# Cross-attention layers: weight copies in two halves, and the place of a head's normalisation in a step

## The chip, the cores and the metric

One Trainium2 chip, eight cores, each with two of the sixteen sequences (batch items) and all the weights. The time is device microseconds of the slowest core for one execution of the whole program.

## The reference, cut to what matters

Three blocks run one after the other on `x` (16 x 128 x 256) with the context `ctx` (same shape): a self-attention over 16 heads with a layer norm, two cross-attention layers with layer norm and residual, and an MLP. The change lies in the two cross layers:

```python
def cross(h, ctx):                      # h: layer norm of x
    q = (h @ wq + bq) in 16 heads of 128
    k = (ctx @ wk + bk) in heads, with one more row bias_k
    v = (ctx @ wv + bv) in heads, with one more row bias_v
    weights = softmax(q @ k.T / sqrt(128))      # 128 x 129 for each head and item
    return (weights @ v) over the heads @ wo + bo
x = x + cross(norm1(x), ctx)
x = x + cross(norm2(x), ctx)
```

## The kernel before, in words

The kernel is written engine by engine, each with its own list of instructions and semaphores between them; the order on an engine is the order in which the code emits it, and each engine carries its list out strictly in that order.

**Weights.** They come in pieces of 128 x 1024 numbers, one transfer each, into a ring of four buffers `raw` (in `load`, on the SyncE queue; a transfer waits until both subtractions of the piece four places back are done). Matrix products are made in three passes with a high part (rounded to the fast format) and a low part of each operand, `three_pass`, L146 to L148. So each piece is split (function `split` on three engines): ScalarE copies it to the high part (L481, all 1024 columns), then VectorE subtracts the high part from columns 0 to 447 (L694) and GpSimd from columns 448 to 1023 (L417), which gives the low part. Both subtractions wait for ScalarE's copy, by the counter `split_hi_act`. `SPLIT_CROSS` says in which step of which layer a piece is split. A piece `qo` serves the queries of two heads and their part of the output product; in both layers one is split in each odd step from 1 to 13 (and 15 in the first). The second layer also splits the MLP's pieces in steps 6, 8, 10 and 12, so that from step 5 to 13 each step has one; the first has other pieces in steps 2, 14, 16, 18 and 19.

**Steps.** A cross layer has 20 steps (16 heads, and four to run out). In step `h` several heads are under way at once. TensorE turns the weights of head h-3 (L1039, transposes), makes the scores of head h-1 (L1129), projects the query of head h, in the first and last steps also a part of keys or values, adds the output product of head h-5 and multiplies the weights of head h-3 with the values (L1048).

ScalarE, in a step: copies the attention output of head h-4 with its bias (`av_hi`, L626), computes the exponentials of head h-1 with their sums (L632, one instruction for each of two items, each with a short read of the accumulator), copies the projected query of head h (L515), and then copies the high part of the piece of step h+1 (`split`).

VectorE, in a step: copies the turned weights of head h-3 out of PSUM (L875), takes the row maxima of head h-1 (L878), makes the low half of head h-4's output (`weighted_low`, L769), normalises a head (`head_norm`: a reciprocal of the sums L777 and a multiply for each of two items, L781) and subtracts the low part of the step's piece (`split`, L694). `head_norm` takes head h-2, whose exponentials were made a step before. In the last four steps it stands at the start.

The semaphores that tie this together: exponentials wait for the maxima, maxima for the scores, scores for the copied query of their head and for the exponentials two heads back (the PSUM bank), transposes for the normalised head, the query projection for both low parts of its piece, the value product for the copied turned weights.

In the trace the small tiles of the cross layers (queries, weights before and after the transposes) are called `v_sb`, as they lie in the self-attention's value buffer; `q0h` are the layer norm's two parts, `bank` is any PSUM bank, `short` and `long` are the two rings of split pieces (`long` for the `qo` pieces).

Of the kernel before, what the change touches and what calls it, by code (L numbers as in the profile page):

```python
# [34 lines left out]
H = 16  # L35
# [3 lines left out]
PIECE = 1024  # L39
# [31 lines left out]
HELD = ("wo0", "qo")  # L71
SHORT = [x for x in PIECES if x[0] not in HELD]
LONG = [x for x in PIECES if x[0] in HELD]
RAW_SLOTS, SHORT_SLOTS, LONG_SLOTS = 4, 5, 4
WARM_UPS, WARM_NORM, WARM_TRANSPOSED = 9, 9, 5
HI_ACT = 1024
# [3 lines left out]
def columns(piece, count=PIECE):  # L80

    return count // 2 if piece in HALVES else count
# [74 lines left out]
def build(nc, d, out):  # L157
    with ExitStack() as ctx:
# [107 lines left out]
        def raw_of(piece):  # L266
            return raw[NUMBER[piece] % RAW_SLOTS]
# [52 lines left out]
        def half_of(tile, u):  # L320

            return tile[:, B * P * (u % 2):B * P * (u % 2) + B * P]
# [8 lines left out]
        def weighted(u):  # L331
            return head_bank(u)[:, B * P:2 * B * P]
# [68 lines left out]
        @block.gpsimd  # L401
        def _(pool):
            pool.memset(eps[:], EPS).then_inc(const, 1)
            pool.memset(mean_w[:], 1.0 / P).then_inc(const, 1)
            pool.memset(ones[:], 1.0).then_inc(const, 1)

            def split(piece):

                if LO_DVE == PIECE:
                    return  # L410
                hi, lo = hi_lo(piece)
                cut = slice(columns(piece, LO_DVE), columns(piece))
                if HI_ACT > LO_DVE:
                    pool.wait_ge(split_hi_act, NUMBER[piece] + 1)
                if HI_ACT < PIECE:
                    pool.wait_ge(split_hi_dve, NUMBER[piece] + 1)
                pool.tensor_tensor(lo[:, cut], raw_of(piece)[:, cut], hi[:, cut].bitcast(F32), ALU.subtract).then_inc(split_lo_pool, 1)  # L417

            def add_bias(n):

                pool.wait_ge(out_bias_in, 16 * B * (n + 1))
                pool.wait_ge(xn_ready, B * (n + 1))

                pool.wait_ge(hT_lo_ready, KT * (n + 1))
                pool.tensor_tensor(flat(X[:]), flat(X[:]), flat(out_bias[:]), ALU.add).then_inc(bias_added, 1)

            def bias_k(ly):

                if ly:
                    pool.wait_ge(s_done, H * ly)  # L430
                for b in range(B):
                    pool.tensor_copy(k_sb[:, :, b, P:P + 1], param(ly, BIAS_K).rearrange("p (h o) -> p h o", o=1)).then_inc(bias_k_ready, 1)

            for piece in SPLIT_AHEAD:
                split(piece)
            for s in range(UNITS):
                p, b = divmod(s, 2)
                for piece in SPLIT_SELF.get(s, []):
                    split(piece)

                pool.wait_ge(rec0_done, 2 * s + 2)

                pool.wait_ge(normA_done, s + 1)
                factor = rsum[1][:, b, :].rearrange("p (i o) -> p i o", o=1).to_broadcast([P, 2, L])
                pool.tensor_tensor(probs[1][b][:], probs[1][b][:], factor, ALU.mult).then_inc(normB_done, 1)  # L445
                if s == SHIFT_STEP - 2:
                    pool.wait_ge(shift_rows_in, 32)
                    pool.tensor_tensor(shift_diff, shift_rows, shift_off, ALU.subtract).then_inc(shift_ready, 1)
                if s == 4:
                    bias_k(0)  # L450
            for piece in SPLIT_BRIDGE:
                split(piece)
            add_bias(0)
            for ly in range(LAYERS):
                for h in range(STEPS):
                    for piece in SPLIT_CROSS[ly].get(h, []):
                        split(piece)
                if ly == 0:
                    bias_k(1)
                    for piece in SPLIT_BETWEEN:  # L460
                        split(piece)
                add_bias(ly + 1)

        @block.scalar
        def _(act):
# [8 lines left out]
            def split(piece):  # L474

                i = NUMBER[piece]
                act.wait_ge(raw_in[i % RAW_SLOTS], 16 * (i // RAW_SLOTS + 1))
                wait_slot(act, piece)
                hi, _ = hi_lo(piece)
                cut = slice(0, columns(piece, HI_ACT))  # L480
                act.activation(hi[:, cut], raw_of(piece)[:, cut], ACT.Copy).then_inc(split_hi_act, 1)  # L481

            def evac(job):
# [136 lines left out]
            for ly in range(LAYERS):  # L620
                for h in range(STEPS):
                    if (u := unit(ly, h - 4)) is not None:
                        act.wait_ge(av_done, u + 1)

                        wait(act, o_done, u - 1)
                        act.activation(half_of(av_hi, u), weighted(u), ACT.Identity, bias=param(ly, BIAS_V, h - 4, 1)).then_inc(av_hi_ready, 1)  # L626
                    if (u := unit(ly, h - 1)) is not None:
                        act.wait_ge(max_done, u + 1)

                        wait(act, t_done, u - 2)  # L630
                        for b in range(B):
                            ins = act.activation(cp[u % 3][:, b, :], SB[u % 2][:, 256 * b:256 * b + P + 1], ACT.Exp,  # L632
                                                 bias=c_nmax[:, u % 3, b:b + 1], accum_out=c_sums[:, u % 3, b:b + 1])
                        ins.then_inc(exp_done, 1)
                    jobs = cross_jobs(ly, h)
                    if h < H:
                        evac(jobs[0])
                    if h == 0:
                        load_table(ACT.Exp)
                    for job in jobs[1:] if h < H else []:  # L640
                        evac(job)

                    for piece in SPLIT_CROSS[ly].get(h + 1, []):
                        split(piece)
                    for job in jobs if h >= H else []:
                        evac(job)
                    if ly == 0 and h in NEXT_SHIFT:

                        half = NEXT_SHIFT.index(h)
                        act.wait_ge(v_ready, H // 4 * (half + 1))  # L650
                        load_shift(act, 1, half)

                load_table(ACT.Sqrt)
                evac_next = iter(job for job in (BETWEEN if ly == 0 else []) if job[0] == "K")
                norm_std(ly + 1)
                if ly == 0:
                    evac(next(evac_next))
                    split(SPLIT_BETWEEN[0])
                scale_offset(ly + 1)
                if ly == 0:  # L660
                    evac(next(evac_next))
                    split(SPLIT_BETWEEN[1])
                for job in evac_next:
                    evac(job)
                if ly == LAYERS - 1:
                    load_table(ACT.Gelu)
# [14 lines left out]
        def _(dve):  # L681
            def split(piece):

                i, (hi, lo) = NUMBER[piece], hi_lo(piece)
                if HI_ACT < PIECE:
                    dve.wait_ge(raw_in[i % RAW_SLOTS], 16 * (i // RAW_SLOTS + 1))
                    wait_slot(dve, piece)
                    cut = slice(columns(piece, HI_ACT), columns(piece))
                    dve.tensor_copy(hi[:, cut], raw_of(piece)[:, cut]).then_inc(split_hi_dve, 1)
                    if HI_ACT < LO_DVE:  # L690
                        dve.wait_ge(split_hi_dve, i + 1)
                dve.wait_ge(split_hi_act, i + 1)
                cut = slice(0, columns(piece, LO_DVE))
                dve.tensor_tensor(lo[:, cut], raw_of(piece)[:, cut], hi[:, cut].bitcast(F32), ALU.subtract).then_inc(split_lo_dve, 1)  # L694

# [75 lines left out]

            def head_norm(ly, h):

                if (u := unit(ly, h - 2)) is not None:
                    i = u % 3
                    dve.wait_ge(exp_done, u + 1)
                    dve.reciprocal(c_rsum[:, i, :], c_sums[:, i, :]).then_inc(rec_done, 1)  # L777
# [87 lines left out]

            for ly in range(LAYERS):
                for h in range(STEPS):
                    if h >= H:

                        head_norm(ly, h)  # L870
                    if (u := unit(ly, h - 3)) is not None:
                        dve.wait_ge(t_done, u + 1)

# [4 lines left out]
                        dve.tensor_reduce(c_nmax[:, u % 3, :], SB[u % 2][:].rearrange("p (b t) -> p b t", b=B)[:, :, 0:P + 1], AX_X,  # L878
                                          ALU.max, negate=True).then_inc(max_done, 1)
                    weighted_low(ly, h)  # L880
                    if h < H:
                        head_norm(ly, h)
                    for piece in SPLIT_CROSS[ly].get(h, []):
                        split(piece)
                    for job in cross_jobs(ly, h):
                        if job[0] == "V":
                            evac(job)
# [380 lines left out]
```

## Time and profile before

| | |
|---|---|
| median of 3 runs | 259.12 us (258.92 to 259.54) |
| the profiled execution: its own time | 259.95 us |
| the profiled execution: span of the slowest core | 258.2 us (cores 256.1 to 258.2) |
| TensorE busy | 246.9 us, 96% |
| VectorE busy | 187.7 us, 73% |
| ScalarE busy | 188.8 us, 73% |
| GpSimd busy | 97.0 us, 38% |
| first cross layer, first query projection to last output product | 124.6 to 180.7 us |
| second cross layer, the same | 188.6 to 239.4 us |

The span runs from the first to the last instruction of the slowest core; the execution's time also has what lies around it. Busy time counts instructions from start to end, also when a part of that is a wait for a port. TensorE's granted clock is 1.00 (full speed) in the stretches from 142 to 168 us and from 207 to 227 us. A timeline row gives the start, the length, the engine, the line in the kernel, the operation and the tiles; where two instructions of one line follow each other, one row stands for both.

### The profile page before, as it was taken

The numbers are of one execution on the slowest core, as the hardware profiler recorded it, in microseconds if no ns is written. First come the engines' busy times: TensorE is split into PE (matmuls) and PEld (weight loads), VectorE is DVE, ScalarE is ACT, GpSimd is POOL, SyncE is SP. The second block draws the span as 40 slices with busy tenths as digits, with TensorE's granted clock in tenths as the row PEclk, the third lists the DMA queues.
The fourth block names the chain that finished last, engine by engine and source line by source line (L and its number), as shares of the span: only waits on it lengthen the run. The fifth ranks groups of instructions, "written<-read, shape, count | busy, mean of one in ns | idle before, by whom it ended". The sixth has DMA issues, their size and how long they took to land.

```text
span 258.2 us, 5740 instructions; the slowest of 8 cores (256.1 to 258.2 us)
## 1 busy us (share of the span) xinstructions
PE 246.9 (96%) x1966; PEld 220.3 (85%) x1966; DVE 187.7 (73%) x449; ACT 188.8 (73%) x493; POOL 97.0 (38%) x82
## 2 busy tenths in 40 slices
PE   6769999999999999999999999999999999999895
PEld 6658977887788878789989999999999999998895
DVE  1456886869577987558766887995957899986631
ACT  5359986879576896665887778976678899965490
POOL 1374564243142635423572222534266255510010
PEclk9979999999999999999999999999999999999999
DMA  6977244732201224162583533345354356700001
GB/s 161 272 204 225 102 140 119 109 89 81 84 17 68 81 86 161 18 230 81 124 260 107 165 110 136 102 167 146 119 165 135 112 178 183 91 3 0 3 1 41
DMA packets 10076, 30.18 MB, mean 117 GB/s; under 512 B 1120, under 2 KB 2880, under 8 KB 10048
## 3 DMA queue, kind: packets, MB, share of 16 engines
q1 hardware_dynamic: 9616, 28.25, 37.4%
q10 hardware_dynamic: 432, 1.57, 2.4%
q8 instruction: 16, 0.26, 0.4%
q14 instruction: 12, 0.10, 0.1%
HBM read 29.54 MB, written 0.28 MB: 115 GB/s over the span
## 4 chain that ended last, share of the span: by engine, by line
PE 69%; DVE 11%; ACT 8%; issue 6%; DMA 3%; SPq 1%; POOL 1%; ACTq 0%
PE bank L146 15%; PE bank L148 12%; PE bank L147 12%; PE bank L1003 6%; PE bank L973 6%; PE bank L988 5%; PE bank L1129 3%; DMA raw<-in_w 3%; PE bank L1048 2%; PE bank L1039 2%; ACT v_sb L632 2%; ACT av_hi L626 2%; DVE av_lo L769 2%; DVE v_sb L781 1%; ACT long_hi L481 1%
## 5 line engine op out<-in xcount | busy, mean ns | idle before, releaser
L417 POOL TENSOR_TENSOR short_lo<-raw,short_hi 128x576 fp32r<-128x576 f32 (+1 forms) x34 | 48.4, 1425 | 59.5 <-ACT short_hi L481 57.3
L417 POOL TENSOR_TENSOR long_lo<-raw,long_hi 128x576 fp32r<-128x576 f32 x17 | 25.6, 1508 | 36.3 <-ACT long_hi L481 36.0
L481 ACT ACTIVATE short_hi<-raw 128x1024 fp32r<-128x1024 f32 (+1 forms) x34 | 34.4, 1011 | 3.9 <-DMA raw<-in_w_halves 2.6
L632 ACT ACTIVATE v_sb<-bank,c_nmax 128x129 f32<-128x129 f32 x64 | 23.0, 366 | 13.5 <-DVE c_nmax L878 13.2
L694 DVE TENSOR_TENSOR short_lo<-raw,short_hi 128x448 fp32r<-128x448 f32 (+1 forms) x34 | 27.8, 817 | 5.0 <-ACT short_hi L481 5.0
L445 POOL TENSOR_TENSOR pB<-pB,rsumB 128x512 f32<-128x512 f32 x16 | 17.0, 1061 | 34.7 <-DVE pA L818 34.7
L805 DVE TENSOR_REDUCE nmaxA<-bank 128x2 f32<-128x512 f32 x16 | 11.0, 688 | 15.3 <-PE bank L973 15.2
L781 DVE TENSOR_SCALAR v_sb<-v_sb,c_rsum 128x128 f32<-128x128 f32 x64 | 21.2, 372 | 1.1
L573 ACT ACTIVATE pA<-bank,nmaxA 128x256 f32<-128x256 f32 x32 | 14.9, 470 | 9.4 <-DVE nmaxA L805 9.2
L146 PE MATMUL bank<-q0h,long_hi 128*128 128x256 f32 x64 | 20.5, 321 | 0.6 <-DVE v_sb L719 0.4
L1129 PE MATMUL bank<-k_sb,v_sb 128*128 128x129 f32 x128 | 19.8, 277 | 0.1
L1048 PE MATMUL bank<-v_sb 128*128 128x128 f32 x128 | 19.5, 274 | 0.0
L146 PE MATMUL bank<-c_lo,short_hi 128*128 128x256 f32 x64 | 19.3, 302 | 0.1
L508 ACT ACTIVATE k_sb<-bank,small 128x256 f32<-128x256 f32 x32 | 13.4, 475 | 7.7 <-PE bank L148 7.6
L146 PE MATMUL bank<-short_lo,c_hi 128*128 128x256 f32 x64 | 18.4, 288 | 0.3 <-ACT k_sb L508 0.3
L146 PE MATMUL bank<-long_lo,av_hi 128*128 128x256 f32 x64 | 18.4, 288 | 0.2 <-DVE av_lo L769 0.2
L626 ACT ACTIVATE av_hi<-bank,small 128x256 fp32r<-128x256 f32 x32 | 15.3, 478 | 4.3 <-PE bank L1048 4.3
L769 DVE SCALAR_TENSOR_TENSOR av_lo<-bank,small,av_hi 128x256 fp32r<-128x256 f32 x32 | 15.3, 479 | 4.0 <-ACT av_hi L626 3.6
L481 ACT ACTIVATE long_hi<-raw 128x1024 fp32r<-128x1024 f32 x17 | 18.0, 1062 | 0.0
L147 PE MATMUL bank<-c_hi,short_lo 128*128 128x256 f32 x64 | 18.0, 281 | 0.0
L147 PE MATMUL bank<-q0h,long_lo 128*128 128x256 f32 x64 | 18.0, 281 | 0.0
L148 PE MATMUL bank<-q0h,long_hi 128*128 128x256 f32 x64 | 18.0, 281 | 0.0
(162 smaller groups left out, 866.2 us busy)
## 6 DMA issues: line engine op xcount, KB each, us to landing
raw<-in_w SPq DMA_DIRECT2D x47, 512.0 KB, 3.5
raw<-in_w_halves SPq DMA_DIRECT2D x4, 256.0 KB, 5.0
v_sb<-shift_dram ACTq DMA_DIRECT2D x2, 512.0 KB, 4.7
u_raw<-in_out_biases SPq DMA_DIRECT2D x6, 128.0 KB, 7.7
shift<-shift_dram SPq DMA_DIRECT2D x1, 512.0 KB, 7.1
shift<-shift_dram ACTq DMA_DIRECT2D x1, 512.0 KB, 5.5
X<-in_x SPq DMA_DIRECT2D x1, 256.0 KB, 3.9
u_raw<-in_u SPq DMA_DIRECT2D x1, 256.0 KB, 4.1
```

The costliest lines, as they stand in the source:

```text
L146: pe.matmul(out, w_hi, m_lo, start=start, stop=False, skip_group_check=skip)
L147: pe.matmul(out, w_lo, m_hi, start=False, stop=False, skip_group_check=skip)
L148: return pe.matmul(out, w_hi, m_hi, start=False, stop=stop, skip_group_check=skip)
L417: pool.tensor_tensor(lo[:, cut], raw_of(piece)[:, cut], hi[:, cut].bitcast(F32), ALU.subtract).then_inc(split_lo_pool, 1)
L481: act.activation(hi[:, cut], raw_of(piece)[:, cut], ACT.Copy).then_inc(split_hi_act, 1)
L626: act.activation(half_of(av_hi, u), weighted(u), ACT.Identity, bias=param(ly, BIAS_V, h - 4, 1)).then_inc(av_hi_ready, 1)
L632: ins = act.activation(cp[u % 3][:, b, :], SB[u % 2][:, 256 * b:256 * b + P + 1], ACT.Exp, bias=c_nmax[:, u % 3, b:b + 1], accum_out=c_sum ...
L694: dve.tensor_tensor(lo[:, cut], raw_of(piece)[:, cut], hi[:, cut].bitcast(F32), ALU.subtract).then_inc(split_lo_dve, 1)
L769: dve.scalar_tensor_tensor(half_of(av_lo, u), weighted(u), param(ly, BIAS_V, h - 4, 1), half_of(av_hi, u).bitcast(F32), ALU.add, ALU.subtr ...
L781: ins = dve.tensor_scalar(row, row, c_rsum[:, i, b:b + 1], None, ALU.mult)
L1048: ins = pe.matmul(weighted(u)[:, P * b:P * b + P], v_sb[:, b, P * (h - 3):P * (h - 3) + P], cpT[u % 2][:, b, :], start=True, stop=True)
L1129: ins = pe.matmul(SB[u % 2][:, 256 * b:256 * b + P + 1], q_sb[u % 2][:, b, :], k_sb[:, h - 1, b, :], start=True, stop=True)
```

## The change

A new function `split_half` on ScalarE copies columns 0 to 511 or 512 to 1023 of a piece. For all pieces of `SPLIT_CROSS` it takes the place of `split`: the first half stands where the whole copy stood, at the end of step h-1, the second in step h, behind the bias copy of an output and ahead of the exponentials. The counter `split_hi_act` now goes up by 2 for each piece. VectorE, which needs only columns 0 to 447, waits for the first half; GpSimd waits for both.

`head_norm` on VectorE takes head h-1 in place of h-2, and stands behind the piece's subtraction, in all steps.

In the diff the first piece is of the tables, the second of GpSimd's `split`, the next three of ScalarE, the rest of VectorE:

```diff
+HALVED = in_steps(SPLIT_CROSS[0], STEPS) + in_steps(SPLIT_CROSS[1], STEPS)
...
-                    pool.wait_ge(split_hi_act, NUMBER[piece] + 1)
+                    pool.wait_ge(split_hi_act, 2 * NUMBER[piece] + 2)
...
+            def split_half(piece, half):
+
+                i = NUMBER[piece]
+                if half == 0:
+                    act.wait_ge(raw_in[i % RAW_SLOTS], 16 * (i // RAW_SLOTS + 1))
+                    wait_slot(act, piece)
+                hi, _ = hi_lo(piece)
+                cut = slice(PIECE // 2 * half, PIECE // 2 * (half + 1))
                 act.activation(hi[:, cut], raw_of(piece)[:, cut], ACT.Copy).then_inc(split_hi_act, 1)
...
                         act.activation(half_of(av_hi, u), weighted(u), ACT.Identity, bias=param(ly, BIAS_V, h - 4, 1)).then_inc(av_hi_ready, 1)
+                    for piece in SPLIT_CROSS[ly].get(h, []):
+                        split_half(piece, 1)
...
                     for piece in SPLIT_CROSS[ly].get(h + 1, []):
-                        split(piece)
+                        split_half(piece, 0)
...
-                dve.wait_ge(split_hi_act, i + 1)
+                dve.wait_ge(split_hi_act, 2 * i + (1 if piece in HALVED else 2))
...
             def head_norm(ly, h):
 
-                if (u := unit(ly, h - 2)) is not None:
+                if (u := unit(ly, h - 1)) is not None:
...
                 for h in range(STEPS):
-                    if h >= H:
-
-                        head_norm(ly, h)
...
                     weighted_low(ly, h)
-                    if h < H:
-                        head_norm(ly, h)
                     for piece in SPLIT_CROSS[ly].get(h, []):
                         split(piece)
+                    head_norm(ly, h)
```

VectorE in steps 5 and 6 of the second cross layer, before (L875 copy, L878 maxima, L769 low half, L777 and L781 normalise, L694 weight subtraction):

```order
L875 COPY v_sb<-bank 128x256
L878 TENSOR_REDUCE c_nmax<-bank 128x2
L769 SCALAR_TENSOR_TENSOR av_lo<-bank,small,av_hi 128x256
L777 RECIPROCAL c_rsum<-c_sums 128x2
L781 TENSOR_SCALAR v_sb<-v_sb,c_rsum 128x128 x2
L694 TENSOR_TENSOR long_lo<-raw,long_hi 128x448
L875 COPY v_sb<-bank 128x256
L878 TENSOR_REDUCE c_nmax<-bank 128x2
L769 SCALAR_TENSOR_TENSOR av_lo<-bank,small,av_hi 128x256
L777 RECIPROCAL c_rsum<-c_sums 128x2
L781 TENSOR_SCALAR v_sb<-v_sb,c_rsum 128x128 x2
L694 TENSOR_TENSOR short_lo<-raw,short_hi 128x448
```

and now (the same lines, moved on by a few numbers: L885, L888, L782, L790 and L794, L707):

```order
L885 COPY v_sb<-bank 128x256
L888 TENSOR_REDUCE c_nmax<-bank 128x2
L782 SCALAR_TENSOR_TENSOR av_lo<-bank,small,av_hi 128x256
L707 TENSOR_TENSOR long_lo<-raw,long_hi 128x448
L790 RECIPROCAL c_rsum<-c_sums 128x2
L794 TENSOR_SCALAR v_sb<-v_sb,c_rsum 128x128 x2
L885 COPY v_sb<-bank 128x256
L888 TENSOR_REDUCE c_nmax<-bank 128x2
L782 SCALAR_TENSOR_TENSOR av_lo<-bank,small,av_hi 128x256
L707 TENSOR_TENSOR short_lo<-raw,short_hi 128x448
L790 RECIPROCAL c_rsum<-c_sums 128x2
L794 TENSOR_SCALAR v_sb<-v_sb,c_rsum 128x128 x2
```

The reciprocal and the multiplies went behind the weight subtraction, and the head that they normalise is the one after.

ScalarE in the same layer, from the bias copy of step 4 to that of step 6, before (L626 bias copy, L632 exponentials, L515 query, L481 high part of a piece):

```order
L626 ACTIVATE av_hi<-bank,small 128x256
L632 ACTIVATE v_sb,c_sums<-bank,c_nmax 128x129 x2
L515 ACTIVATE v_sb<-bank,small 128x256
L481 ACTIVATE long_hi<-raw 128x1024
L626 ACTIVATE av_hi<-bank,small 128x256
L632 ACTIVATE v_sb,c_sums<-bank,c_nmax 128x129 x2
L515 ACTIVATE v_sb<-bank,small 128x256
L481 ACTIVATE short_hi<-raw 128x1024
L626 ACTIVATE av_hi<-bank,small 128x256
```

and now (L637, L645, L526, L492), to the second half behind the bias copy of step 6:

```order
L637 ACTIVATE av_hi<-bank,small 128x256
L645 ACTIVATE v_sb,c_sums<-bank,c_nmax 128x129 x2
L526 ACTIVATE v_sb<-bank,small 128x256
L492 ACTIVATE long_hi<-raw 128x512
L637 ACTIVATE av_hi<-bank,small 128x256
L492 ACTIVATE long_hi<-raw 128x512
L645 ACTIVATE v_sb,c_sums<-bank,c_nmax 128x129 x2
L526 ACTIVATE v_sb<-bank,small 128x256
L492 ACTIVATE short_hi<-raw 128x512
L637 ACTIVATE av_hi<-bank,small 128x256
L492 ACTIVATE short_hi<-raw 128x512
```

Each copy of 1024 columns became two of 512, with a bias copy between them.

## Rows read from the trace of the kernel before

**Rows 1.** The page, part 1: busy time, share of the span, instructions, by engine.
```profile
PE 246.9 (96%) x1966; PEld 220.3 (85%) x1966; DVE 187.7 (73%) x449; ACT 188.8 (73%) x493; POOL 97.0 (38%) x82
```

**Rows 2.** Timeline, TensorE, cross layers: start us, us, engine, line, operation, tiles, count.
```profile
146.54 0.60 PE L1048 MATMUL bank<-v_sb 128*128 128x128 f32 x4
147.26 0.44 PE L1039 MATMUL bank<-small,v_sb 128*128 128x128 f32 x2
...
149.39 0.60 PE L1048 MATMUL bank<-v_sb 128*128 128x128 f32 x4
149.84 0.38 PE L1039 MATMUL bank<-small,v_sb 128*128 128x128 f32 x2
...
168.67 0.44 PE L1039 MATMUL bank<-small,v_sb 128*128 128x128 f32 x2
...
208.57 0.44 PE L1039 MATMUL bank<-small,v_sb 128*128 128x128 f32 x2
...
224.62 0.44 PE L1039 MATMUL bank<-small,v_sb 128*128 128x128 f32 x2
```

**Rows 3.** Timeline, second cross layer, 214 to 217, VectorE and GpSimd.
```profile
214.67 1.43 POOL L417 TENSOR_TENSOR long_lo<-raw,long_hi 128x576 fp32r<-128x576 f32 x1 [1.09 <-ACT long_hi L481]
...
214.39 0.43 DVE L875 COPY v_sb<-bank 128x256 f32<-128x256 f32 x1
214.84 0.43 DVE L878 TENSOR_REDUCE c_nmax<-bank 128x2 f32<-128x258 f32 x1
215.18 0.48 DVE L769 SCALAR_TENSOR_TENSOR av_lo<-bank,small,av_hi 128x256 fp32r<-128x256 f32 x1
215.57 0.16 DVE L777 RECIPROCAL c_rsum<-c_sums 128x2 f32<-128x2 f32 x1
215.77 0.61 DVE L781 TENSOR_SCALAR v_sb<-v_sb,c_rsum 128x128 f32<-128x128 f32 x2
216.30 0.61 DVE L694 TENSOR_TENSOR long_lo<-raw,long_hi 128x448 fp32r<-128x448 f32 x1
```

**Rows 4.** Timeline, VectorE and GpSimd, two places where weight subtractions meet.
```profile
128.56 0.63 DVE L694 TENSOR_TENSOR long_lo<-raw,long_hi 128x448 fp32r<-128x448 f32 x1 [0.55 <-ACT long_hi L481]
...
128.61 1.85 POOL L417 TENSOR_TENSOR long_lo<-raw,long_hi 128x576 fp32r<-128x576 f32 x1 [1.76 <-ACT long_hi L481]
...
187.45 1.43 POOL L417 TENSOR_TENSOR short_lo<-raw,short_hi 128x576 fp32r<-128x576 f32 x1 [1.59 <-ACT short_hi L481]
...
187.85 1.50 DVE L694 TENSOR_TENSOR short_lo<-raw,short_hi 128x448 fp32r<-128x448 f32 x1
```

**Rows 5.** Timeline, second cross layer, 213 to 216, ScalarE.
```profile
213.18 0.47 ACT L515 ACTIVATE v_sb<-bank,small 128x256 f32<-128x256 f32 x1
213.53 1.06 ACT L481 ACTIVATE long_hi<-raw 128x1024 fp32r<-128x1024 f32 x1
214.48 0.48 ACT L626 ACTIVATE av_hi<-bank,small 128x256 fp32r<-128x256 f32 x1
215.30 0.37 ACT L632 ACTIVATE v_sb<-bank,c_nmax 128x129 f32<-128x129 f32 x1 [0.34 <-DVE c_nmax L878]
...
216.00 0.47 ACT L515 ACTIVATE v_sb<-bank,small 128x256 f32<-128x256 f32 x1
```

**Rows 6.** Timeline, start of the kernel, ScalarE: a copy of half a piece.
```profile
9.73 0.63 ACT L481 ACTIVATE short_hi<-raw 128x512 fp32r<-128x512 f32 x1 [1.32 <-DMA raw<-in_w_halves]
10.27 0.58 ACT L497 ACTIVATE k0h<-bank 128x512 fp32r<-128x512 f32 x1
```

**Rows 7.** Timeline, first cross layer, step 1: ScalarE, TensorE, VectorE.
```profile
129.12 0.47 ACT L515 ACTIVATE v_sb<-bank,small 128x256 f32<-128x256 f32 x1
...
129.64 0.71 PE L1129 MATMUL bank<-k_sb,v_sb 128*128 128x129 f32 x4
...
130.39 0.43 DVE L878 TENSOR_REDUCE c_nmax<-bank 128x2 f32<-128x258 f32 x1 [1.21 <-PE bank L1129]
```

More of the change, by code:

```diff
@@ L480, in split @@
                 cut = slice(0, columns(piece, HI_ACT))
+                act.activation(hi[:, cut], raw_of(piece)[:, cut], ACT.Copy).then_inc(split_hi_act, 2)
+            def split_half(piece, half):
[5 more added lines that the diff above has]
+                cut = slice(PIECE // 2 * half, PIECE // 2 * (half + 1))
                 act.activation(hi[:, cut], raw_of(piece)[:, cut], ACT.Copy).then_inc(split_hi_act, 1)
```

## The prediction

> **What bounds the kernel now.** I read the page first: over the whole span TensorE is busy 96%, VectorE and ScalarE 73% each and GpSimd 38% [rows 1]. The share is an average, so I went to the timeline of TensorE in the two cross layers, where the change lies. The mark to look for is the gap between the value product (L1048) and the next head's transposes (L1039): 0.45 us when nothing is late (149.39 to 149.84), but 0.72 us at 146.54 to 147.26 [rows 2]. The longer gap comes once in two steps: five times in the first layer, from 147.26 to 168.67, so (168.67 - 147.26) / 4 = 5.35 us for a pair of steps; four times in the second, from 208.57 to 224.62, so 16.05 / 3 = 5.35 us again. The gaps cost 0.27 us each.
>
> What is late is the normalised head. In the VectorE timeline GpSimd's subtraction runs from 214.67 to 216.10, the two normalising multiplies (L781) begin at 215.77, and the next VectorE instruction starts at 216.30 [rows 3]. So the second multiply ends 0.20 us after GpSimd ends; the first had to wait for it. Two other collisions say that this is mutual [rows 4]: a VectorE weight subtraction that began at 187.85 inside a GpSimd one (187.45 to 188.88) took 1.50 us instead of 0.61 and ended 0.47 us after GpSimd; and GpSimd's at 128.61, 0.05 us behind VectorE's, took 1.85 us instead of 1.43. VectorE instructions that read PSUM (copy, maximum, the low half of the head's output) show no such wait. **The weight subtractions of both engines and the normalising multiplies go one after the other, whichever starts first.**
>
> **The change, part by part.**
>
> *Halves on ScalarE.* A whole piece holds ScalarE 0.95 us (213.53 to 214.48) [rows 5]. A 512-column copy lasts 0.63 us and frees the engine after 0.54 (9.73 to 10.27) [rows 6]. Two cost 2 x 0.54 - 0.95 = 0.13 us more per piece. From step 4 on, the bias copy of a head's output (L626) stands between them; in steps 1 to 3 of a layer the halves follow each other and only the 0.13 remains. What matters more is that GpSimd waits for the second half, which stands behind the bias copy.
>
> The Trainium skill's page "VectorE: DVE Perf Modes", section "The TRN2 errata — SBUF-src ops pay a fixed extra latency per instruction", counts 224 cycles plus one per column at 1.2 GHz for a ScalarE copy, so by it two halves would cost an estimated 0.19 us over the whole piece; 0.06 us more in each of eight pairs would make the forecast below 264.4. I keep the spacings of the rows.
>
> *Order on VectorE.* A step was: copy, maximum, low half, normalise the head of the step before, weight subtraction. It is now: copy, maximum, low half, weight subtraction, normalise the head whose exponentials belong to this very step. No instruction is added. The added waits are two. The normalisation waits for exponentials that wait for this step's maximum: 0.46 us from maximum to exponentials (214.84 to 215.30) and 0.70 for these (215.30 to 216.00) [rows 3, 5]. Behind the normalisation on VectorE stands the next step's copy, behind that the next maximum. And the VectorE weight subtraction, which used to come after GpSimd's, now comes before the normalisation: one of the two, split or multiplies, meets GpSimd's 1.43 us in every step with a piece.
>
> *What is late next.* The transposes get their head almost a step earlier, so the 0.27 us goes. The query projection of a step is evacuated by ScalarE behind the exponentials, and the next scores need it; ScalarE then does half a piece, the bias copy and the other half, and only then does GpSimd start. That closes a loop from one GpSimd subtraction to the one two steps on:
>
> GpSimd end to end of the VectorE subtraction 0.47 [rows 4]; reciprocal 0.20 and the two multiplies 2 x 0.20; copy 0.45 (214.39 to 214.84); maximum to exponentials 0.46; exponentials 0.70; query 0.35 (213.18 to 213.53); half 0.54; bias copy 0.35, as the query's, which is of the same size; second half 0.63; 0.08 until GpSimd starts (213.53 + 1.06 to 214.67); GpSimd 1.43 [rows 3 to 6]. **Sum 6.06 us for two steps, 0.71 over the 5.35 of now.** This is the loop when GpSimd is ready before VectorE's subtraction.
>
> When VectorE's subtraction is first, GpSimd waits 1.85 - 1.43 = 0.42 us for it and the multiplies wait for GpSimd: 0.20 + 0.45 + 0.46 + 0.70 + 0.35 + 0.54 + 0.35 + 0.63 + 0.08 + 0.42 + 1.43 = **5.61 us, 0.26 over now.**
>
> Row 128.61 shows GpSimd let in 0.42 us later, before VectorE's 0.63 us were over. By the Trainium skill ("SBUF — State Buffer", section "SBUF: two separate sides") the shared ports are held for the whole instruction; then the second loop would be 0.16 us longer, and with two such pairs the forecast 264.2. The row decides, and I keep 0.42.
>
> *Which comes first.* After the query copy starts at q, GpSimd is ready at q + 0.35 + 0.54 + 0.35 + 0.63 + 0.08 = q + 1.95. In a step where the scores wait for that query copy, VectorE's subtraction is ready at q + 0.52 (129.12 to 129.64) + 0.75 (to 130.39) + 0.34 (214.84 to 215.18) + 0.39 (215.18 to 215.57) = q + 2.00 [rows 3, 5, 7]. GpSimd leads by 0.05 us, less than these readings tell apart. In the first layer, where only odd steps have a piece, I therefore give half the pairs to each loop. In the second every step from 5 to 13 has one, VectorE comes to its copy later still because the step before held a subtraction too, and GpSimd leads clearly: in the first loop VectorE gets to its next subtraction 0.47 + 0.60 + 0.45 + 0.34 + 0.39 = 2.25 us after a GpSimd end, GpSimd starts again 6.06 / 2 - 1.43 = 1.60 after it. All four pairs take 0.71 there.
>
> *Sum.* Four pairs in each layer (steps 7 to 15; steps 5 to 13): 4 x (0.71 + 0.26) / 2 + 4 x 0.71 = 1.9 + 2.8 = **+4.8 us**. A weight transfer starts when a piece's subtractions are done, about a step later now; the ring of four buffers leaves it more than a step, so I count nothing; without that cover each late piece would cost what ScalarE then waits. The profiled execution of 259.95 us (span 258.2, the rest lies outside it) would become 264.7; it stood 0.83 above the median of 259.12, which becomes **263.9 us**.
>
> **The rivals.**
>
> *VectorE's subtraction first in all pairs.* 8 x 0.26 = +2.1, 261.2 us; in the second layer alone +1.0, 260.2. For it: the lead is 0.05 us in the first layer. Against: the dense second layer. Chance 0.20.
>
> *Faster: TensorE without gaps.* VectorE needs only 0.45 + 0.34 + 0.39 + 0.61 + 0.20 + 0.40 = 2.39 us per step when it never waits for GpSimd, under the (5.35 - 0.27) / 2 = 2.54 that a pair without the gap leaves. If its subtraction starts 0.42 us or more before GpSimd is ready, the hold drops out, the second loop falls to 5.19 and below 5.35, and the pairs go to between 5.19 and 5.35 - 0.27 = 5.08. Nine gaps then give back 1.4 to 2.4 us: about 257.2. For it: the normalisation leaves the path between two transposes, and ScalarE's bias copy no longer stands behind a whole piece. Against: rows 3 and 4, and q + 2.00 against q + 1.95. Chance 0.12.
>
> *Nothing moves.* The loop ends within a few hundredths of 5.35, because gap and new wait are of like size, or because the halves change the order only from step 4 on and the early steps give back what the later ones lose: 259.1. Chance 0.06.
>
> *Forecast*, the first loop in the second layer and a mixture up to the first loop everywhere in the first: chance 0.62.
>
> **How the numbers follow.** The upper end is the first loop in ten pairs (one more in each layer): +7.1, 266.2. The lower end is the second loop in the second layer alone, 260.2. Outside remain the faster case, no change and the odd mishap, under 0.2 together. A measurement of this kernel tells about 0.2% (0.5 us) from no change. Slower by more: 0.62 + 0.20 = 0.82; within: 0.06; faster: 0.12.
>
> **What would show it.** In TensorE's timeline of the changed kernel the 0.72 us before the transposes in the cross layers should be gone, with new waits before the scores (for the query copy) and before the query projection (for a weight subtraction), and pairs of about 6.06 us in the second layer and 5.6 to 6.1 in the first. In VectorE's, a weight subtraction of about 1.5 us that ends 0.47 us after GpSimd, or multiplies ending 0.20 us after it. ScalarE should show two rows of 0.63 us per piece with the bias copy between. I am wrong if VectorE's subtraction and GpSimd's overlap without either growing, if the pairs stay at or under 5.35, or if the time moves outside the two cross layers.

## The result, and the profile after

The change makes the kernel slower: 263.56 us median (262.9 to 263.79, 4 runs) against 259.33 us (258.92 to 260.13, 4 runs) for the kernel before beside it, a ratio of 1.0155 with a 95% interval of 1.0123 to 1.0187. That is +4.2 us where +4.8 was forecast. A few executions of some kernels fell into a slower state (279 to 287 us); they are left out of every median and ratio below.

The profile page of the changed kernel, parts 1 and 4: busy time of the engines, the chain that ended last by engine, and its lines.

```profile
PE 250.3 (96%) x1966; PEld 221.9 (85%) x1966; DVE 195.0 (75%) x449; ACT 191.2 (73%) x518; POOL 96.2 (37%) x82
...
PE 65%; DVE 21%; ACT 5%; issue 5%; DMA 2%; SPq 0%; DVEq 0%; ACTq 0%
PE bank L147 14%; PE bank L149 12%; PE bank L148 12%; PE bank L1012 6%; DVE long_lo L707 6%; PE bank L982 6%; PE bank L997 5%; PE bank L1138 3%; DVE av_lo L782 2%; DVE short_lo L707 2%; DMA u_raw<-in_u 2%; DVE c_nmax L888 2%; PE bank L1057 2%; DVE v_sb L794 2%; DVE v_sb L885 2%
```

Against [rows 1], VectorE's busy time grew from 187.7 to 195.0 us, although it does the same instructions (x449). In sum its weight subtractions of 448 columns take 50.2 us where they took 35.1, and the normalising multiplies 17.1 where they took 21.2: the growth is waiting inside the subtractions. VectorE's weight subtraction (L707) is now a sizeable item of the chain.

TensorE's timeline, the rows that answer to [rows 2]: value product (L1057), transposes (L1048), scores (L1138), first product of the query projection.

```profile
149.00 0.38 PE L1048 MATMUL bank<-small,v_sb 128*128 128x128 f32 x2
...
151.45 0.60 PE L1057 MATMUL bank<-v_sb 128*128 128x128 f32 x4
151.90 0.38 PE L1048 MATMUL bank<-small,v_sb 128*128 128x128 f32 x2
152.11 0.61 PE L1138 MATMUL bank<-k_sb,v_sb 128*128 128x129 f32 x4
152.89 0.38 PE L147 MATMUL bank<-q0h,long_hi 128*128 128x256 f32 x1 [0.16 <-DVE long_lo L707]
...
154.41 0.60 PE L1057 MATMUL bank<-v_sb 128*128 128x128 f32 x4
154.85 0.38 PE L1048 MATMUL bank<-small,v_sb 128*128 128x128 f32 x2
155.36 0.71 PE L1138 MATMUL bank<-k_sb,v_sb 128*128 128x129 f32 x4
...
166.55 0.38 PE L1048 MATMUL bank<-small,v_sb 128*128 128x128 f32 x2
...
212.30 0.38 PE L1048 MATMUL bank<-small,v_sb 128*128 128x128 f32 x2
...
235.71 0.38 PE L1048 MATMUL bank<-small,v_sb 128*128 128x128 f32 x2
```

The gap ahead of the transposes is gone in both kinds of step (151.45 to 151.90, 154.41 to 154.85: 0.45 and 0.44 us). Two new waits took its place. The scores start 0.51 us after the transposes in one step of a pair (154.85 to 155.36), 0.21 in the other: over the whole span TensorE's weight loads for the scores stood idle 5.3 us for the copied query (`v_sb L526`), where it was 0.3 before. And the query projection waits for VectorE's subtraction (`long_lo L707`). A pair of steps takes (166.55 - 149.00) / 3 = 5.85 us in the first layer and (235.71 - 212.30) / 4 = 5.85 us in the second, where 5.35 stood.

How long the two layers took, from the start of the first query projection to the start of the last output product, in each profiled execution:

| kernel | first layer, us | second layer, us | both |
|---|---|---|---|
| before | 180.39 - 124.60 = 55.79 | 239.13 - 188.59 = 50.54 | 106.33 |
| changed | 181.00 - 123.39 = 57.61 | 242.58 - 189.19 = 53.39 | 111.00 |

So +1.82 and +2.85, together +4.67 us, and all of it lies in the cross layers: the stretch between them takes 8.20 us before and 8.19 after. The span grew by less, 258.2 to 261.6, because the slowest core of this execution came to the first layer 1.2 us earlier than the core of the other page did.

Why 5.85: the first layer's loop in three timelines, GpSimd, VectorE and ScalarE.

```profile
150.94 1.42 POOL L418 TENSOR_TENSOR long_lo<-raw,long_hi 128x576 fp32r<-128x576 f32 x1 [4.44 <-ACT long_hi L492]
...
150.99 1.84 DVE L707 TENSOR_TENSOR long_lo<-raw,long_hi 128x448 fp32r<-128x448 f32 x1
152.76 0.15 DVE L790 RECIPROCAL c_rsum<-c_sums 128x2 f32<-128x2 f32 x1
152.94 0.48 DVE L794 TENSOR_SCALAR v_sb<-v_sb,c_rsum 128x128 f32<-128x128 f32 x2
153.34 0.42 DVE L885 COPY v_sb<-bank 128x256 f32<-128x256 f32 x1
153.68 0.42 DVE L888 TENSOR_REDUCE c_nmax<-bank 128x2 f32<-128x258 f32 x1
...
154.13 0.37 ACT L645 ACTIVATE v_sb<-bank,c_nmax 128x129 f32<-128x129 f32 x1 [1.55 <-DVE c_nmax L888]
...
154.83 0.47 ACT L526 ACTIVATE v_sb<-bank,small 128x256 f32<-128x256 f32 x1
155.19 0.64 ACT L492 ACTIVATE long_hi<-raw 128x512 fp32r<-128x512 f32 x1
155.71 0.48 ACT L637 ACTIVATE av_hi<-bank,small 128x256 fp32r<-128x256 f32 x1
156.07 0.64 ACT L492 ACTIVATE long_hi<-raw 128x512 fp32r<-128x512 f32 x1
...
156.79 1.42 POOL L418 TENSOR_TENSOR long_lo<-raw,long_hi 128x576 fp32r<-128x576 f32 x1 [4.44 <-ACT long_hi L492]
...
156.84 1.84 DVE L707 TENSOR_TENSOR long_lo<-raw,long_hi 128x448 fp32r<-128x448 f32 x1
```

GpSimd starts 0.05 us ahead of VectorE's subtraction (150.94 and 150.99, again 156.79 and 156.84). VectorE's then takes 1.84 us instead of 0.61 and ends 0.47 us after GpSimd. From GpSimd's end at 152.36 the way goes: reciprocal at 152.76, multiplies 152.94, copy 153.34, maximum 153.68, exponentials 154.13, query 154.83, first half 155.19, bias copy 155.71, second half 156.07 to 156.71, GpSimd 156.79 to 158.21. That closes the loop in 158.21 - 152.36 = 5.85 us. The query projection needs the low parts of both engines; it starts at 152.89, behind VectorE's end (152.83) and not behind GpSimd's (152.36), so it is the lengthened subtraction that it waits for. In the second layer, GpSimd and VectorE:

```profile
214.06 1.42 POOL L418 TENSOR_TENSOR short_lo<-raw,short_hi 128x576 fp32r<-128x576 f32 x1 [1.31 <-ACT short_hi L492]
217.19 1.42 POOL L418 TENSOR_TENSOR long_lo<-raw,long_hi 128x576 fp32r<-128x576 f32 x1 [1.72 <-ACT long_hi L492]
...
214.80 1.16 DVE L707 TENSOR_TENSOR short_lo<-raw,short_hi 128x448 fp32r<-128x448 f32 x1
217.53 1.57 DVE L707 TENSOR_TENSOR long_lo<-raw,long_hi 128x448 fp32r<-128x448 f32 x1
```

Here GpSimd leads by 0.74 and 0.34 us, and VectorE's subtraction takes 1.16 and 1.57 us; both end 0.48 to 0.49 us after GpSimd. The way round is the same: from GpSimd's end at 218.61 over the maximum at 219.93, the exponentials at 220.39 and the second half at 222.33 to GpSimd's start for the next `qo` piece at 223.05, 5.86 us after 217.19.

### The profile page after: what moved, and what is told of

The parts are those of the page before. It is cut to its first block, busy times and chain, and to the rows that moved or that the text cites. A ratio compares the mean times of both kernels' runs of the same rounds, so it can differ in the third digit from the quotient of the medians.

```text
span 261.6 us, 5771 instructions; the slowest of 8 cores (260.8 to 261.6 us)
## 1 busy us (share of the span) xinstructions
PE 250.3 (96%) x1966; PEld 221.9 (85%) x1966; DVE 195.0 (75%) x449; ACT 191.2 (73%) x518; POOL 96.2 (37%) x82
## 3 DMA queue, kind: packets, MB, share of 16 engines
q10 hardware_dynamic: 432, 1.57, 3.1%
## 4 chain that ended last, share of the span: by engine, by line
PE 65%; DVE 21%; ACT 5%; issue 5%; DMA 2%; SPq 0%; DVEq 0%; ACTq 0%
PE bank L147 14%; PE bank L149 12%; PE bank L148 12%; PE bank L1012 6%; DVE long_lo L707 6%; PE bank L982 6%; PE bank L997 5%; PE bank L1138 3%; DVE av_lo L782 2%; DVE short_lo L707 2%; DMA u_raw<-in_u 2%; DVE c_nmax L888 2%; PE bank L1057 2%; DVE v_sb L794 2%; DVE v_sb L885 2%
## 5 line engine op out<-in xcount | busy, mean ns | idle before, releaser
L418 POOL TENSOR_TENSOR long_lo<-raw,long_hi 128x576 fp32r<-128x576 f32 x17 | 24.8, 1460 | 43.9 <-ACT long_hi L492 42.6
L645 ACT ACTIVATE v_sb<-bank,c_nmax 128x129 f32<-128x129 f32 x64 | 23.2, 371 | 16.6 <-DVE c_nmax L888 16.2
L707 DVE TENSOR_TENSOR short_lo<-raw,short_hi 128x448 fp32r<-128x448 f32 (+1 forms) x34 | 29.7, 875 | 4.0 <-ACT short_hi L482 3.5
L482 ACT ACTIVATE short_hi<-raw 128x1024 fp32r<-128x1024 f32 (+1 forms) x24 | 23.8, 991 | 2.0 <-DMA raw<-in_w_halves 1.7
L707 DVE TENSOR_TENSOR long_lo<-raw,long_hi 128x448 fp32r<-128x448 f32 x17 | 23.2, 1367 | 0.4 <-ACT long_hi L482 0.3
L1138 PE MATMUL bank<-k_sb,v_sb 128*128 128x129 f32 x128 | 21.3, 289 | 1.5 <-ACT v_sb L526 0.2
L1138 PEld LDWEIGHTS bank<-k_sb,v_sb 128*128 128x128 f32 x128 | 16.7, 190 | 5.4 <-ACT v_sb L526 5.3
L1057 PE MATMUL bank<-v_sb 128*128 128x128 f32 x128 | 19.5, 274 | 0.0
L637 ACT ACTIVATE av_hi<-bank,small 128x256 fp32r<-128x256 f32 x32 | 15.4, 481 | 5.4 <-PE bank L1057 5.4
L492 ACT ACTIVATE long_hi<-raw 128x512 fp32r<-128x512 f32 x30 | 18.7, 638 | 0.0
```

The source lines that it names most:

```text
L1057: ins = pe.matmul(weighted(u)[:, P * b:P * b + P], v_sb[:, b, P * (h - 3):P * (h - 3) + P], cpT[u % 2][:, b, :], start=True, stop=True)
L1138: ins = pe.matmul(SB[u % 2][:, 256 * b:256 * b + P + 1], q_sb[u % 2][:, b, :], k_sb[:, h - 1, b, :], start=True, stop=True)
```

## The experiments

Three readings of the same result were set against each other. *Serial theory:* the weight subtractions of VectorE and GpSimd and the normalising multiplies exclude one another, and the second half, behind the bias copy, pushes GpSimd into the path. *Rival A:* the late normalisation costs it, as it waits for the exponentials of its own step. *Rival B:* the additional ScalarE instructions cost it. The kernels of a group ran beside runs of the kernel before on the same chip.

### One part of the change alone

Halves without the late normalisation: `head_norm` as before,

```diff
-                if (u := unit(ly, h - 1)) is not None:
+                if (u := unit(ly, h - 2)) is not None:
...
                     weighted_low(ly, h)
+                    if h < H:
+                        head_norm(ly, h)
                     for piece in SPLIT_CROSS[ly].get(h, []):
                         split(piece)
-                    head_norm(ly, h)
```

> Halves on ScalarE as in the change, normalisation where the kernel before has it. Serial theory (the weight subtractions of VectorE and GpSimd and the normalising multiplies go one after the other, and GpSimd's now starts behind the second half): the multiplies again end 0.2 us after GpSimd, GpSimd starts later in the step than before, pairs of steps 5.5 to 5.9 us, 261 to 264 us. Rival A (the late normalisation, which waits for the exponentials of its own step, is the whole cost): 259.3 us, within 0.5. Rival B (the extra ScalarE instruction, 0.13 us for each of 27 pieces, is the cost): 259.3 to 262.5 us with pairs of 5.35 to 5.5 us and ScalarE without idle time in the first layer.

Measured: 264.6 us, ratio 1.0202 (1.015 to 1.0254), 0.6 us above the range given; most pairs take about 5.8 us, inside the range for them, and one in the first layer 6.03. The halves alone are as slow as the whole change (the intervals overlap; the cross layers take 111.29 us here and 111.00 there). Rival A is out as the whole cost. Timelines of this kernel, VectorE, GpSimd and TensorE:

```profile
151.14 0.15 DVE L790 RECIPROCAL c_rsum<-c_sums 128x2 f32<-128x2 f32 x1
151.33 1.38 DVE L794 TENSOR_SCALAR v_sb<-v_sb,c_rsum 128x128 f32<-128x128 f32 x2
152.63 0.61 DVE L707 TENSOR_TENSOR long_lo<-raw,long_hi 128x448 fp32r<-128x448 f32 x1
...
151.01 1.41 POOL L418 TENSOR_TENSOR long_lo<-raw,long_hi 128x576 fp32r<-128x576 f32 x1 [4.38 <-ACT long_hi L492]
...
151.60 0.60 PE L1061 MATMUL bank<-v_sb 128*128 128x128 f32 x4
152.76 0.44 PE L1052 MATMUL bank<-small,v_sb 128*128 128x128 f32 x2 [0.56 <-DVE v_sb L794]
```

GpSimd runs from 151.01 to 152.42, the multiplies take 1.38 us instead of 0.48 and let VectorE go on 0.21 us after GpSimd's end, and the transposes wait: 1.16 us from the value product to them, where [rows 2] show 0.72. It is the gap of the kernel before, made longer.

The late normalisation with whole copies is the other part alone: the tables, `split` on three engines and the counter as before, `head_norm` as in the change.

> Whole copies on ScalarE as before, normalisation moved to the end of the step as in the change. Serial theory: GpSimd starts where it did before, so its end comes earlier in VectorE's step; VectorE's subtraction waits for it, not the multiplies; pairs 5.0 to 5.5 us, 258 to 260 us. Rival A (the late normalisation is the cost): about the changed kernel, 263.5 us, pairs 5.85. Rival B (extra ScalarE instruction): no loss, pairs 5.08 or less, 257 us.

Measured: 259.68 us, ratio 1.0021 (0.9986 to 1.0055): no difference that these runs can tell. In its timeline GpSimd starts 0.72 us ahead of VectorE's subtraction, which takes 1.19 us:

```profile
150.08 1.43 POOL L417 TENSOR_TENSOR long_lo<-raw,long_hi 128x576 fp32r<-128x576 f32 x1 [3.97 <-ACT long_hi L481]
...
150.80 1.19 DVE L694 TENSOR_TENSOR long_lo<-raw,long_hi 128x448 fp32r<-128x448 f32 x1
151.91 0.15 DVE L777 RECIPROCAL c_rsum<-c_sums 128x2 f32<-128x2 f32 x1
```

The wait moved from the multiplies to the subtraction, and the pair stays at about 5.4 us (150.08 to 155.48 from one GpSimd start to the next).

### The halves, but together

```diff
-                    for piece in SPLIT_CROSS[ly].get(h, []):
-                        split_half(piece, 1)
...
                     for piece in SPLIT_CROSS[ly].get(h + 1, []):
                         split_half(piece, 0)
+                        split_half(piece, 1)
```

> The changed kernel, but the second half stands directly behind the first, at the end of the step before: the same number of instructions, late normalisation, only GpSimd's start is not pushed behind the bias copy. Serial theory: GpSimd starts about where it does with whole copies (0.1 us later), so the time is that of the late normalisation alone, 259.75, to 1.5 us more: 259.7 to 261.3 us, pairs 5.35 to 5.6. Rival B (the extra ScalarE instructions): no better than the change, 263 us or more.

Measured: 259.64 us, ratio 1.0015 (0.9997 to 1.0032). The same instructions as in the change, only the second half is back ahead of the bias copy, and the loss is gone. Rival B is out as an account of the 4 us: what costs is the place of the second half, not the number of copies. A small price of the copies does show in the pairs, 5.50 us here against 5.40 with the late normalisation alone; the earlier steps make it good, and over both layers it is 107.00 against 106.96 us.

### GpSimd out of the way

In the changed kernel and in the one before, GpSimd subtracts 64 columns of a piece instead of 576, from step 5 of each layer on; the low parts of the other 512 columns are left out:

```diff
+CUT = [x for ly in range(LAYERS) for x in in_steps({s: v for s, v in SPLIT_CROSS[ly].items() if s >= 5}, STEPS)]
...
-                cut = slice(columns(piece, LO_DVE), columns(piece))
+                cut = slice(columns(piece, LO_DVE), columns(piece, LO_DVE + 64) if piece in CUT else columns(piece))
```

> The changed kernel, but from step 5 of each cross layer on GpSimd subtracts only 64 columns of a piece, not 576 (the low parts of the other 512 columns are left at what the buffer held): this work is left out. Serial theory: VectorE's subtraction takes 0.6 us again, pairs fall from 5.85 to 5.0 to 5.1 us, 254 to 256 us. Rivals A and B: VectorE's wait for the exponentials and ScalarE's extra time are still there, pairs 5.5 us or more, 261 us or more.

> The kernel before with the same work left out on GpSimd (64 columns subtracted, not 576, from step 5 of each cross layer on). Serial theory: the 0.27 us ahead of the transposes goes, pairs of 5.0 to 5.1 us, 255 to 256.5 us, and within 0.7 us of the changed kernel with the same cut. Rivals A and B: pairs here 5.08 to 5.35, and the changed kernel with the cut stays 3 to 4 us above this one.

Measured: 256.34 us, ratio 0.9882 (0.9851 to 0.9912), for the changed kernel, 0.3 us above the range given; 256.26 us, ratio 0.9878 (0.9832 to 0.9924), for the one before. The 4.2 us between them have become 0.1. In the changed kernel with the cut, GpSimd and VectorE:

```profile
151.66 0.33 POOL L419 TENSOR_TENSOR long_lo<-raw,long_hi 128x64 fp32r<-128x64 f32 x1 [4.71 <-ACT long_hi L493]
...
149.84 0.17 DVE L791 RECIPROCAL c_rsum<-c_sums 128x2 f32<-128x2 f32 x1 [0.48 <-ACT v_sb L646]
150.04 0.48 DVE L795 TENSOR_SCALAR v_sb<-v_sb,c_rsum 128x128 f32<-128x128 f32 x2
...
151.78 0.68 DVE L708 TENSOR_TENSOR long_lo<-raw,long_hi 128x448 fp32r<-128x448 f32 x1
152.39 0.15 DVE L791 RECIPROCAL c_rsum<-c_sums 128x2 f32<-128x2 f32 x1
```

The subtraction takes 0.68 us, so little is left of the wait; the normalisation still waits for the exponentials of its step (0.48 us at 149.84), and that costs nothing now. The pair is 5.01 us (151.66 to 156.67, GpSimd's next start).

### The price of GpSimd's columns in the loop

The pieces of the cross layers get their own share for VectorE, `LO_CROSS`; this kernel is the changed one with 512.

```diff
+CROSS = in_steps(SPLIT_CROSS[0], STEPS) + in_steps(SPLIT_CROSS[1], STEPS)
+LO_CROSS = 512
...
+def low_by_vector(piece):
+
+    return LO_CROSS if piece in CROSS else columns(piece, LO_DVE)
...
-                cut = slice(columns(piece, LO_DVE), columns(piece))
+                cut = slice(low_by_vector(piece), columns(piece))
...
-                cut = slice(0, columns(piece, LO_DVE))
+                cut = slice(0, low_by_vector(piece))
```

> The changed kernel with VectorE subtracting 512 of a cross piece's columns and GpSimd 512 (before: 448 and 576); the whole result is computed. Serial theory: GpSimd's 1.42 us in the loop become 1.27, VectorE's part behind it grows by 0.07, so a pair falls by 0.09 us, from 5.85 to 5.76, over about ten pairs 0.9 us: 262.3 to 263.2. If the loop did not run through GpSimd's subtraction, VectorE's 0.07 us more would make it slower or leave it: 263.5 to 264.2.

Measured: 262.9 us, ratio 1.0136 (1.0111 to 1.0161) to the kernel before; 0.7 us less than the changed kernel, in another group of runs, and the intervals of the two ratios overlap. The pairs tell them apart: 5.78 us in place of 5.85, where 5.76 was expected, and the cross layers fell from 111.00 to 109.88 us. GpSimd's length is in the loop, and a shorter one pays even with VectorE's part longer.

### A version that is faster than both

If GpSimd's subtraction is too long for its place, the kernel before can be helped by the same table: 640 columns for VectorE in the cross layers, 384 for GpSimd. And the same with the late normalisation.

> The kernel before, with VectorE subtracting 640 columns of each piece of the cross layers and GpSimd 384 (before: 448 and 576). Serial theory: GpSimd takes 0.95 us and ends as the multiplies begin, so these no longer wait; VectorE's subtraction takes 0.2 us more, which fits (0.34 + 0.34 + 0.39 + 0.19 + 0.40 + 0.81 = 2.47 us a step against 2.52 of TensorE). Nine gaps of 0.27 us go: 256.5 to 257.5 us. If VectorE's busy time were the bound, it would be slower than before, by 0.2 us in each of 27 steps with a piece: up to 264.

> The late normalisation with whole copies, and VectorE subtracting 640 columns of a cross piece, GpSimd 384. Serial theory: GpSimd ends 0.5 us earlier, about when VectorE's subtraction is ready; pairs 5.02 to 5.1 us, 256.3 to 257.5 us. If the wait for the exponentials of the same step bounds this order, pairs stay at 5.3 us or more and the time at 259 us or more.

Measured: 256.09 us, ratio 0.9871 (0.9841 to 0.9901), for the kernel before with 640, 0.4 us below the range given: 3.2 us faster than before, 7.5 than the change, with the whole result computed. With the late normalisation 257.59 us, ratio 0.9946 (0.9924 to 0.9967), just over the range given. Timelines of the kernel before with 640, and of the late one, in the second layer, where each step has a piece:

```profile
209.02 1.02 POOL L424 TENSOR_TENSOR short_lo<-raw,short_hi 128x384 fp32r<-128x384 f32 x1 [1.51 <-ACT short_hi L488]
...
209.74 0.16 DVE L784 RECIPROCAL c_rsum<-c_sums 128x2 f32<-128x2 f32 x1
209.94 0.48 DVE L788 TENSOR_SCALAR v_sb<-v_sb,c_rsum 128x128 f32<-128x128 f32 x2
210.33 0.82 DVE L701 TENSOR_TENSOR short_lo<-raw,short_hi 128x640 fp32r<-128x640 f32 x1
```

```profile
207.62 1.02 POOL L424 TENSOR_TENSOR long_lo<-raw,long_hi 128x384 fp32r<-128x384 f32 x1 [1.49 <-ACT long_hi L488]
...
208.38 0.94 DVE L701 TENSOR_TENSOR long_lo<-raw,long_hi 128x640 fp32r<-128x640 f32 x1
```

In the first GpSimd needs 1.02 us, ends at 210.04, 0.10 us into the multiplies, and these take 0.48 us as if alone. In the second GpSimd starts 0.76 us ahead of VectorE's subtraction, which takes 0.94 us instead of 0.81. In the order of before GpSimd's work falls beside the copy, the maximum and the low half, which read PSUM; in the late order the subtraction comes before GpSimd's end.

Then a column count on either side:

> The kernel before with VectorE subtracting 576 columns of a cross piece and GpSimd 448. Serial theory: GpSimd takes 1.11 us and ends 0.2 us into the multiplies, whose second half then ends 0.4 us after they began unhindered, early enough for the transposes: 256.0 to 257.0 us, as with 640. If the gain of 640 came from something else that grows with GpSimd's relief, this is half way: 257.5 us or more.

> The kernel before with VectorE subtracting 704 columns of a cross piece and GpSimd 320. Serial theory: nothing is left to wait for GpSimd, and VectorE's step in the second layer is 2.47 + 0.07 = 2.54 us, over TensorE's 2.52: no better than 640, up to 0.8 us above it, 256.1 to 257.0 us. If GpSimd's length were still in the path, 0.16 us less of it in each of nine pairs would give 254.7 us.

Measured: 256.34 us, ratio 0.9873 (0.9839 to 0.9906), with 576, and 256.74 us, ratio 0.9898 (0.9872 to 0.9924), with 704. 576 and 640 are alike; with 704 nothing more is won, and a pair of steps takes 5.16 us against 5.10 with 640.

## Why the prediction was right, point by point

*Forecast and mechanism.* 263.9 us was forecast, in a range of 260.2 to 266.2; 263.56 was measured. The gap ahead of the transposes went, waits ahead of the scores and of the query projection came, VectorE's subtraction grows and ends 0.47 us after GpSimd. Two of the signs came with another size: the pairs of the second layer take 5.85 us, not about 6.06, and the subtraction takes 1.84 us in the first layer and 1.15 to 1.58 in the second, not about 1.5. The time outside the layers did not move, and the weight transfers, counted as nothing, cost nothing: ScalarE stood idle ahead of none of the 50 copies of a half. The layers took 1.82 and 2.85 us more, where 1.9 and 2.8 were summed.

*The size of the first loop* was off: 6.06 us forecast, 5.85 found. Of the difference of 0.21 us, 0.11 is the copy: 0.45 us was read from 214.39 to 214.84 [rows 3], while in the changed kernel the maximum follows it after 0.34 (153.34 to 153.68). Another 0.07 is the reciprocal, which starts 0.40 us after GpSimd's end, before the subtraction's last 0.07 is over. The rest is hundredths in the other terms. I took an interval that can hold a wait for a term.

*Which comes first* was left open for the first layer, and half of the pairs went to each loop. All of them are the first loop: GpSimd led by 0.05 us in both rows shown, just the lead that was reckoned (1.95 against 2.00) and called too small to tell. Half and half gave 5.84 us a pair, the first loop alone is 5.85: a loop too long by 0.21 us and a mixture that should not have been made cancelled out. That the layer agrees with the sum to 0.1 us is luck in part.

*The number of pairs in the second layer* was four (steps 5 to 13). There the pair from 6 to 8 took 5.59 us only, from 206.71 to 212.30, and the four from step 8 to 16 5.85 each: after the last piece in step 13 the loop ran on once more. Forecast 4 x 0.71; found 0.24 + 3 x 0.50 + 0.81, the last against a pair of 5.04 us in the kernel before: 2.55 us, and 0.3 in the first steps. Here too errors cancelled: a loop too long, against a pair and the first steps that were not counted.

*Halves on ScalarE* were reckoned at 0.13 us more a piece, two spacings of 0.54 less 0.95. Rows 155.19 and 155.71 show 0.52 a half, so 0.09. The Trainium skill's page "VectorE: DVE Perf Modes", section "The TRN2 errata — SBUF-src ops pay a fixed extra latency per instruction", leads to an estimated 0.19; the rows decide for 0.09. The kernel with the halves together has 0.10 us a pair more than the late normalisation alone, about this price, and loses nothing by it over the layers.

*What of the change does the harm* the prediction did not separate: it made one loop of both parts. The runs show that the second half's place behind the bias copy costs all of it that can be measured, and the late normalisation alone nothing that can.

*The exclusion of VectorE and GpSimd* was right, and it is what the Trainium skill ("SBUF — State Buffer", section "SBUF: two separate sides") says of the pair of ports that the two engines share: who starts first keeps it, the other stands still. The trace agrees: 1.84 us instead of 0.61 for a subtraction that began 0.05 us late. It agrees less with the page's "for the whole instruction": a second engine gets in a little before the first one's row ends (the last section has the figures), as the prediction took from row 128.61. *The rivals:* GpSimd never came second in a pair of the first layer, so neither the second loop nor the faster case came up. The faster case's arithmetic holds where GpSimd is short: with the cut the pair is 5.01 us, a little under the 5.08 reckoned.

What stays open: whether the late normalisation alone is faster or slower by some tenths (0.9986 to 1.0055), and whether it gives back anything of the halves' loss (1.0202 with its interval against 1.0155).

## What to carry to other kernels

Ask of an engine's early finish whom it lets start, and what that one excludes: a transfer of work from one place in a step to another is decided by the instructions that cannot run beside each other, here three on VectorE and GpSimd, not by the engine that the edit relieves. Before moving such a step, shorten the longest of the excluding instructions; a share set once for the whole program (448 of 1024 columns) can be wrong for one stage, and one number there was worth 3.2 us. When a loop over several engines is summed from a trace, take each term from a row where the next instruction was not waiting for something else.

## What the runs showed of the hardware that was not expected

A lead of 0.05 us decides who of the two engines waits: the one that came second lost 1.23 us (1.84 instead of 0.61) in each pair of the first layer, without exception from step 7 to 13 (leads of 0.05 and 0.06 us).

The wait ends a little before the first engine's row does, whichever is first. GpSimd's subtraction takes 1.42 to 1.43 us alone. Behind VectorE's by 0.05, 0.16 and 0.23 us it took 1.85 us (128.61 in the kernel before), 1.73 (176.99) and 1.67 (193.24, both in the changed kernel). That is 0.42, 0.31 and 0.24 us more, so each time it got in 0.47 us after VectorE's start, in rows of 0.61 to 0.63 us. VectorE's held subtraction ends 0.47 us after GpSimd and takes 0.61 alone, so it got in about 0.14 us before GpSimd's row ended.

A VectorE instruction behind a held one does not wait for its full length either: the reciprocal started 0.07 us before the held subtraction ended (150.99 + 1.84 = 152.83, against 152.76). It is so behind one that hardly waited, too (151.78 + 0.68 = 152.46, against 152.39, with GpSimd's part cut).
